# A GRU over 128 steps: the input share computed in blocks, the order of the gates, and two small arrays kept in PSUM

## The edit

The input share is computed in eight blocks of 16 steps. A block's products use four column groups with 32 stationary columns each (16 steps, two batch rows), so that one step's two rows of a group lie in partitions 32j + 2 at and 32j + 2 at + 1. One product with a window of 98 columns of the identity then moves the rows of all four groups to their places; three such products a step replace the twelve. The next block's products are put into steps 1 to 4 of each block, and VectorE adds the bias in steps 6 and 7. The products of a step come in three groups of 64 columns: reset gate, hidden share, update gate. The turned reset gate and the sum inside the tanh are written to PSUM. The sigmoid of the update gate is taken on the 64 columns in PSUM before they are turned, and its result is turned behind the first scan. The biases are loaded as each column group needs them (13 loads instead of 7), and the transposed output of the layer before is stored with the two batch rows side by side.

```diff
+                for j in range(QUADS):
+                    mm = nc.tensor.matmul(m.ps[SLAB * j:SLAB * (j + 1), GI + c % 2, PARTS[part]], m.x3T[:, k, SLAB * c:SLAB * (c + 1)],
+                                          w_in[:, k, j, gates], start=(k == 0), stop=(k == KT - 1),
+                                          tile_position=(0, SLAB * j), skip_group_check=True)
...
             def inject(t):
-                if t >= 2:
-                    pe.wait_ge(z_turned, t - 1)
-                for g, f in ((RH, slice(0, 2)), (Z, 2), (NI, 3)):
-                    for j in range(QUADS):
-                        mm = product(g, t, j, m.ident[:, at::STEPS], gi[:, h, j, f], start=True, stop=(g == NI))
+                for g, f in ((R, slice(0, 1)), (HID, slice(1, 2)), (Z, slice(2, 4))):
+                    mm = nc.tensor.matmul(m.ps[0:REACH, g + t % 2, 0:gi[:, c, f].free_size()], m.ident[:, B * at:B * at + REACH],
+                                          gi[:, c, f], start=True, stop=False, skip_group_check=True)
...
             def gates(t):
-                for g, w_g, done in ((RH, w_rh, rn_ps), (Z, w_z, z_ps)):
+                for g, w_g, done in ((R, w_r, r_ps), (HID, w_h, h_ps), (Z, w_z, z_ps)):
+                    if g == Z:
+                        pe.wait_ge(ni_turned, t + 1)
                     for k in range(KT):
                         for j in range(QUADS):
                             mm = product(g, t, j, state[:, k, :, 1], w_g[:, k, j], start=False, stop=(k == KT - 1))
...
             for t in range(N):
                 gates(t)
+                c, at = divmod(t, STEPS)
+                if c + 1 < BLOCKS and 1 <= at <= 4:
+                    block_share(c + 1, (at - 1) // KT, (at - 1) % KT)
                 if t + 1 < N:
                     inject(t + 1)
-                if t < KT * PIECES:
-                    later_share(t)
...
                 act.wait_ge(r_turned, t + 1)
-                nc.scalar.activation(rz..., r_cols[:, 0:COLS], ACT.Sigmoid).then_inc(pair_s, 1)
-                act.wait_ge(z_turned, t + 1)
-                nc.scalar.activation(z3..., z_cols[:, 0:COLS], ACT.Sigmoid).then_inc(nz_s, 1)
+                nc.scalar.activation(rz..., r_cols(t)[:, 0:COLS], ACT.Sigmoid).then_inc(pair_s, 1)
+                act.wait_ge(z_ps, t + 1)
+                nc.scalar.activation(z_rows, bank(Z, t), ACT.Sigmoid).then_inc(z_rows_s, 1)
                 act.wait_ge(npre_s, t + 1)
...
-                v.transpose(half(1), bank(NI, t)).then_inc(ni_turned, 1)
-                dve.wait_ge(rn_ps, t + 1)
-                v.transpose(spread(r_cols), bank(RH, t)).then_inc(r_turned, 1)
-                v.transpose(half(0), hidden(t)).then_inc(pair_s, 1)
-                dve.wait_ge(z_ps, t + 1)
-                v.transpose(spread(z_cols), bank(Z, t)).then_inc(z_turned, 1)
+                v.transpose(half(1), added(t)).then_inc(ni_turned, 1)
+                c, at = divmod(t, STEPS)
+                if c + 1 < BLOCKS and 6 <= at <= 7:
+                    take_block(c + 1, at - 6)
+                dve.wait_ge(r_ps, t + 1)
+                v.transpose(spread(r_cols(t)), bank(R, t)).then_inc(r_turned, 1)
+                dve.wait_ge(h_ps, t + 1)
+                v.transpose(half(0), bank(HID, t)).then_inc(pair_s, 1)
                 dve.wait_ge(pair_s, 2 * (t + 1))
-                v.tensor_tensor_scan(npre, rz, halves[:, 0:2 * COLS], 0.0, ALU.mult, ALU.add).then_inc(npre_s, 1)
+                v.tensor_tensor_scan(npre(t), rz, halves[:, 0:2 * COLS], 0.0, ALU.mult, ALU.add).then_inc(npre_s, 1)
+                dve.wait_ge(z_rows_s, t + 1)
+                v.transpose(z_cols, z_rows).then_inc(nz_s, 1)
                 dve.wait_ge(nz_s, 2 * (t + 1))
```

More of the change, by code:

```diff
@@ L43 @@
 UNITS = D // QUADS
-HALVES = B
-STEPS = N // HALVES
 SLAB = 32
+STEPS = SLAB // B
+BLOCKS = N // STEPS
 class Chain:
@@ L84, in program @@
         m.x3T = sb("x3T", [P, KT, B * N])
-        m.gi_bias = sb("gi_bias", [P, 2, 3 * D])
+        m.gi_bias = sb("gi_bias", [P, 2, 3 * UNITS])
         m.cond_w = sb("cond_w", [P, KT * 8 * D])
-        m.gi = sb("gi", [P, HALVES, 4 * D])
+        m.gi = sb("gi", [P, BLOCKS, 4 * UNITS])
         m.h0 = sb("h0", [P, B, KT])
@@ L134, in __init__ @@
         self.kz = m.cond_w[:].rearrange("p (u g h t) -> p u g h t", u=2, g=2, h=8)
-        w = Space(m.gi[:].rearrange("p h n -> p (h n)"))
+        w = Space(m.gi[:].rearrange("p c n -> p (c n)"))
         self.qT = w.take(2 * 2 * P).rearrange("p (u g t) -> p u g t", u=2, g=2)
@@ L1230, in _ @@
             h.both(B - 1)
[L1232 to L1235, removed]
+            pool.wait_ge(m.gru_loaded, 16 * GRU_LOADS)
+            nc.gpsimd.tensor_tensor(m.gi_bias[:, 0, 0:2 * UNITS], m.gi_bias[:, 0, 0:2 * UNITS], m.gi_bias[:, 1, 0:2 * UNITS], ALU.add)
+            nc.gpsimd.tensor_copy(m.gi[:].rearrange("p c (g f) -> p c g f", g=4)[:, :, 1],
+                                  m.gi_bias[:, 1, 2 * UNITS:].unsqueeze(1).broadcast_to([P, BLOCKS, UNITS]))
 class Space:
@@ L1605, in copy_x3 @@
         act.wait_ge(s.x3T_ps, c + 1)
-        nc.scalar.activation(m.x3T[:].rearrange("p k (h b t) -> p b k h t", h=HALVES, b=B)[:, c],
-                             bank(s.X3B, 0, D).rearrange("p (k h t) -> p k h t", k=KT, h=HALVES), ACT.Copy).then_inc(s.x3T_s, 1)
+        nc.scalar.activation(m.x3T[:].rearrange("p k (t b) -> p b k t", b=B)[:, c],
+                             bank(s.X3B, 0, D).rearrange("p (k t) -> p k t", k=KT), ACT.Copy).then_inc(s.x3T_s, 1)
     steps = Mem()
@@ L1671, in feed_gpsimd @@
     return steps
+GRU_LOADS = 3 * QUADS + 1
 def load_gru(sp, a, m):
@@ L1678, in load_gru @@
                      a["L3_cond_W_hh"][UNITS * j:UNITS * (j + 1)].rearrange("(k u) n -> u k n", u=SLAB)).then_inc(m.gru_loaded, 16)
-    bih, bhh = a["L3_cond_b_ih"], a["L3_cond_b_hh"]
-    sp.dma_start(m.gi_bias[:, 0], bih.unsqueeze(0).broadcast_to([P, 3 * D])).then_inc(m.gru_loaded, 16)
-    sp.dma_start(m.gi_bias[:, 1], bhh.unsqueeze(0).broadcast_to([P, 3 * D])).then_inc(m.gru_loaded, 16)
+    for i, bias in enumerate((a["L3_cond_b_ih"], a["L3_cond_b_hh"])):
+        quads = bias.rearrange("(g j f) -> j g f", g=3, j=QUADS)
+        for j in range(QUADS):
+            sp.dma_start(m.gi_bias[SLAB * j:SLAB * (j + 1), i].rearrange("p (g f) -> p g f", g=3),
+                         quads[j].unsqueeze(0).broadcast_to([SLAB, 3, UNITS])).then_inc(m.gru_loaded, 16)
     sp.dma_start(m.h0[:], a["stateT"]).then_inc(m.gru_loaded, 16)
@@ L1692, in phase_gru @@
     w = Space(m.work)
-    gi = m.gi[:].rearrange("p h (j g f) -> p h j g f", j=QUADS, g=4)
-    x3T = m.x3T[:].rearrange("p k (h n) -> p k h n", h=HALVES)
+    gi = m.gi[:].rearrange("p c (g f) -> p c g f", g=4)
     states = w.take((N + 2) * STRIDE)
-    r_cols, z_cols = w.take(UNITS), w.take(UNITS)
+    z_rows = w.take(UNITS)
     halves = w.take(2 * UNITS)
     rz = w.take(2 * COLS)
-    z3 = w.take(3 * COLS)
-    npre = w.take(2 * COLS)
+    z3 = w.take(3 * UNITS)
     res = w.take(B * D)
-    names = ("gru_bias gru_gi_ps gru_later_ps gru_gi gru_zeroed gru_first gru_injected gru_rn_ps gru_z_ps gru_ni_turned "
-             "gru_r_turned gru_z_turned gru_r_and_hidden gru_n_and_z gru_npre gru_state gru_back_ps gru_summed gru_stored").split()
@@ L1704, in phase_gru @@
[L1704 to L1710, removed]
+    names = ("gru_bias gru_block_ps gru_gi gru_zeroed gru_first gru_injected gru_r_ps gru_h_ps gru_z_ps gru_ni_turned "
+             "gru_r_turned gru_z_rows gru_n_and_z gru_r_and_hidden gru_npre gru_state gru_back_ps gru_summed gru_stored").split()
@@ L1711, in phase_gru @@
+    (bias_s, block_ps, gi_s, zeroed, set_s, injected, r_ps, h_ps, z_ps, ni_turned,
+     r_turned, z_rows_s, nz_s, pair_s, npre_s, state_s, back_ps, summed, stored) = [sem(x) for x in names]
+    R, HID, Z, GI = 0, 2, 4, 6
+    PARTS = (slice(0, UNITS), slice(UNITS, 3 * UNITS))
+    REACH = SLAB * (QUADS - 1) + B
     bank = lambda g, t: m.ps[:, g + t % 2, 0:UNITS]
-    hidden = lambda t: m.ps[:, RH + t % 2, UNITS:2 * UNITS]
+    r_cols = lambda t: m.ps[:, R + t % 2, UNITS:2 * UNITS]
+    npre = lambda t: m.ps[:, R + t % 2, 2 * UNITS:2 * UNITS + 2 * COLS]
@@ L1714, in phase_gru @@
+    added = lambda t: m.ps[:, Z + t % 2, UNITS:2 * UNITS]
     spread = lambda v: v.rearrange("p (c k) -> p k c", k=KT)
+    z_cols = z3.rearrange("p (c k s) -> p k c s", k=KT, s=3)[:, :, :, 2]
     half = lambda s: halves.rearrange("p (c k s) -> p k c s", k=KT, s=2)[:, :, :, s]
     w_quads = m.w_hh[:].rearrange("p k (g j f) -> p k j g f", g=3, j=QUADS)
-    w_rh, w_z = w_quads[:, :, :, 0:3:2], w_quads[:, :, :, 1]
+    w_r, w_z, w_h = w_quads[:, :, :, 0], w_quads[:, :, :, 1], w_quads[:, :, :, 2]
@@ L1720, in phase_gru @@
+    w_in = m.w_ih[:].rearrange("p k (g j f) -> p k j g f", g=3, j=QUADS)
     triples = lambda t: states[:, STRIDE * (t + 1):STRIDE * (t + 1) + 3 * COLS]
@@ L1725, in _, with block_share, inject @@
         def _(pe):
[L1726 to L1736, removed]
```

(58 more changed lines are left out.)

## The program it belongs to

```python
def cell(h, x):                      # h: [B, 256], 128 steps, one after the other
    gi = x @ W_ih + b_ih
    gh = h @ W_hh + b_hh
    i_r, i_z, i_n = jnp.split(gi, 3, axis=-1)
    h_r, h_z, h_n = jnp.split(gh, 3, axis=-1)
    r = sigmoid(i_r + h_r)
    z = sigmoid(i_z + h_z)
    n = tanh(i_n + r * h_n)
    h_new = (1.0 - z) * n + z * h
x = x + scan of cell over the 128 steps, started from cond_2048
```

## Where the time went without the edit

| what | value |
|---|---|
| time, median of 3 (lowest to highest) | 485.9 us (485.22 to 486.24) |
| span of the profiled execution, slowest core | 483.7 us |
| spans of the 8 cores | 473.2 to 483.7 us |
| TensorE busy | 355.6 us (74%) |
| TensorE weight loads busy | 271.5 us (56%) |
| VectorE busy | 237.0 us (49%) |
| ScalarE busy | 150.8 us (31%) |

### One profiled run, no edit

How to read it: one execution, slowest core, us unless ns; L and a number is a source line. 1 busy time by engine, 2 the same in 40 slices (tenths; PEclk the granted TensorE clock), 3 DMA queues, 4 the chain that set the end, 5 groups by cost and what they waited for, 6 DMA issues and landing times.

```text
span 483.7 us, 18726 instructions; the slowest of 8 cores (473.2 to 483.7 us)
## 1 busy us (share of the span) xinstructions
PE 355.6 (74%) x8412; PEld 271.5 (56%) x8412; DVE 237.0 (49%) x991; ACT 150.8 (31%) x602; POOL 28.7 (6%) x42
## 2 busy tenths in 40 slices
PE   3055999777799999888887666666666666666664
PEld 2012434433679899787576555555555555555553
DVE  3464443654433334331455655555555555555554
ACT  1002235366323223412232332333323323323332
POOL 8200000000011001120000000000000000000000
PEclk9555557979999999998899999999999999999998
DMA  2423619996000000000000000000000000000000
GB/s 69 118 80 91 210 57 281 332 283 193 1 1 1 2 1 1 1 1 0 3 5 4 3 4 5 4 4 4 4 4 5 4 3 4 5 3 4 5 4 24
DMA packets 12294, 22.12 MB, mean 46 GB/s; under 512 B 2450, under 2 KB 9590, under 8 KB 11958
## 3 DMA queue, kind: packets, MB, share of 16 engines
q1 hardware_dynamic: 11904, 20.82, 14.0%
q10 hardware_dynamic: 310, 0.10, 0.1%
HBM read 19.43 MB, written 1.44 MB: 43 GB/s over the span
## 4 chain that ended last, share of the span: by engine, by line
DVE 19%; PE 19%; ACT 11%; issue 3%; DVEq 0%
PE ps L1739 18%; DVE work L1824 7%; ACT work L1788 5%; ACT work L1790 5%; DVE work L1833 5%; DVE work L1825 5%; DVE work L1827 2%; PE ps L1730 1%; PE ps L1779 0%; DVE gi L1809 0%; DVE work L1840 0%; PE ps L1736 0%; DVEq L1723 0%; DVE ps L1819 0%
## 5 line engine op out<-in xcount | busy, mean ns | idle before, releaser
L1739 PE MATMUL ps<-w_hh,work 128*2 128x128 f32 (+1 forms) x4096 | 108.0, 246 | 72.8 <-DVE work L1833 72.8
L1739 PEld LDWEIGHTS ps<-w_hh,work 128*2 128x2 f32 x4096 | 82.6, 85 | 98.1 <-DVE work L1833 96.5
L1739 PE MATMUL ps<-gi,ident 128*2 128x64 f32 (+1 forms) x3072 | 80.3, 237 | 0.8 <-DVE ps L1819 0.8
L1786 ACT ACTIVATE work<-work 128x4 f32<-128x4 f32 x128 | 26.5, 207 | 163.5 <-DVE work L1824 163.5
L1824 DVE STREAM_TRANSPOSE work<-ps 128x64 f32<-128x64 f32 x128 | 32.3, 252 | 68.2 <-PE ps L1739 68.0
L1739 PEld LDWEIGHTS ps<-gi,ident 128*2 128x2 f32 x3072 | 62.0, 85 | 2.4 <-DVE ps L1819 1.2
L1833 DVE TENSOR_TENSOR_SCAN work<-work 128x12 f32<-128x12 f32 x128 | 23.4, 183 | 35.2 <-ACT work L1790 35.2
L1822 DVE STREAM_TRANSPOSE work<-ps 128x64 f32<-128x64 f32 x128 | 35.9, 280 | 0.7 <-PE ps L1739 0.7
L1825 DVE STREAM_TRANSPOSE work<-ps 128x64 f32<-128x64 f32 x128 | 33.6, 262 | 0.0
L904 DVE TENSOR_REDUCE cols<-ps 128x2 f32<-128x512 f32 x32 | 21.2, 688 | 24.5 <-PE ps L401 24.0
L401 PE MATMUL ps<-ring 75*128 75x256 bf16 x64 | 18.5, 413 | 18.5 <-DMA ring<-k_scratch 17.2
(11 more groups left out here) (188 smaller groups left out, 417.1 us busy)
## 6 DMA issues: line engine op xcount, KB each, us to landing
big<-in_L_cond_qkv_w SPq DMA_DIRECT2D x1, 6144.0 KB, 24.4
ring<-in_L_cond_out_w SPq DMA_DIRECT2D x1, 2048.0 KB, 29.3
ring<-in_L_cond_ffn_w SPq DMA_DIRECT2D x2, 1024.0 KB, 23.0
cond_w<-in_L_cond_ada_w SPq DMA_DIRECT2D x1, 1536.0 KB, 6.9
ring<-q_scratch SPq DMA_DIRECT2D x4, 288.0 KB
ring<-k_scratch SPq DMA_DIRECT2D x4, 288.0 KB
k_scratch<-work SPq DMA_DIRECT2D x4, 192.0 KB, 6.3
w_qkv<-in_L_cond_W_qkv SPq DMA_DIRECT2D x1, 768.0 KB, 7.6
```

The lines of the kernel that those rows point to most:

```text
L1739: return nc.tensor.matmul(m.ps[SLAB * j:SLAB * j + B, g + t % 2, 0:w.free_size()], state, w, tile_position=(0, SLAB * j), skip_group_check ...
L1786: nc.scalar.activation(rz.rearrange("p (c s) -> p c s", s=2)[:, :, 1], r_cols[:, 0:COLS], ACT.Sigmoid).then_inc(pair_s, 1)
```

## On the chip

Run time went down by 3.9%.

The changed kernel took 467.0 us (466.2 to 467.8) beside 485.9 us (485.2 to 486.2) of the kernel before in the same rounds: ratio 0.9605, 95% interval 0.9582 to 0.9628. One further execution of the kernel before, at 500.8 us, fell in a slower state of the chip and is left out. The forecast was 455, with a range of 448 to 464: faster, but by 19 us instead of 31.

The account below looks back on a forecast made before the run. The prediction took the loop's closed chain of waits, 1.90 us a step, as the bound. A step of 1.68 to 1.70 us saves 27 us in 128 steps: 485.9 - 27 - 3.5 gives 455, 8 times in 10 between 448 and 464.

Parts of the forecast that it names:

- the time up to the tanh: In each step: reset gate's result 0.45 us after the products' start, first scan near 1.17, tanh near 1.22 instead of 1.44.
- the turn of the update gate fits beside the tanh: At a step's end: this turn adds no time, and 0.46 us stay from the tanh to the next products.
- the start: Ahead of the loop: 4.53 us of wide products become 32 records, 0.66 us or twice that at the slower clock; 3 us less.
- TensorE's slack: Inside the loop: the next block's products lie in TensorE's idle time and add nothing to a step.
- the rival: Copying products in each step take 275 ns per record, 1.65 us behind 0.66; step 2.3 us, kernel 535 us; slower 0.04.
- a sum that left something out: In each step: three copying products, 6 records of 0.12 us, take 0.7 us behind 0.66 of gates, ending before the state.

## Afterwards

### Why the prediction was right on the sign and too large on the size

**The main cause.** The kernel went from 485.9 to 467.0 us because the products of the reset gate now come alone and first: VectorE starts 0.47 us after the first product of a step instead of 0.68, and the step, a closed chain, takes 1.74 us instead of 1.90. With VectorE's turn of the reset gate made to wait for the hidden share as well, and all else as changed, the step took 1.95 us and the kernel 492.1. A second part of the change is what makes this possible. Splitting the products brings 32 more records of products and weight loads a step, and three wide copying products in place of twelve small ones take 36 away. With the small ones put back the changed kernel took 507.0 us, and the kernel before with the products split and the reset gate first, the twelve small ones kept, 505.7 us. In both TensorE got 70.5 to 70.8 records a us (14,102 and 14,163 in 200 us) and stood idle in between for nothing that the profile shows, each time at the border of a block of 256 records; the changed kernel needs 63.7 and the kernel before 59.1.

**Right: the time up to the tanh.** The forecast had the reset gate's result after 0.45 us, and the tanh after 1.22. The product group measured 0.45, and in the run without the update gate's turn the tanh began 1.24 us after the products (331.37 - 330.13), 1.69 us a step, where 1.68 to 1.70 were forecast. The way there was another one: the forecast let the first scan follow the reset gate's sigmoid, but in the trace it followed the turn of the hidden share, which took 298 ns and ended 0.05 us behind that sigmoid (352.05 against 352.00 on core 2). That the two lie so close is luck.

**Wrong: "the turn of the update gate fits beside the tanh".** This is the term that was mis-sized. The forecast gave the turn no time of its own and let the tanh end last; with the 208 ns of the old turn that would have held. The new one took 294 ns with every third place as its target, and ended 0.06 us after the tanh (352.54 against 352.48). With the turn left out the kernel took 460.0 us instead of 467.0: about 7 of the 12 us by which the forecast was off. About half of the 86 ns between them goes with the old turn's place: it ran right behind two other turns, and in the kernel before with the products split, where it began after a wait, the same turn took 251 ns. Whether the stride of the target or the source in SBUF makes the rest was not tried.

**Wrong in size: the start.** The forecast's text had some 3 us and its sum 3.5, less work ahead of the loop. From the stage's first product to the first state's scan 2.1 us were saved (7.40 to 5.26): VectorE's clearing of PSUM now ends 0.47 us behind those products, and the first step's own products ran at the slower clock. Of these 2.1 us, 1.0 was given back in the next step, which took 2.74 us: the granted clock was 0.50 up to 239.6 us, where the kernel before, after 4.5 us of unbroken wide products, had 0.99 to 1.00 from 235.2 us on. The Trainium skill, in "TensorE: Matmul & The Clock Gate", section "Part 1: The HAM clock gate", describes the gate between 1.2 and 2.4 GHz as following how busy TensorE has been; these rows agree. I had counted the slower clock for the products ahead of the loop and not for the first steps, in which TensorE bounds the chain (1.38, 1.39 and 1.34 us for pieces that later take 0.74 and 0.85).

**Missed: long steps.** The forecast put the block products inside the loop into TensorE's slack. Steps that hold them mostly take 1.75 to 1.76 us, since TensorE's own pieces then sum to 1.70 to 1.81 us (0.85 + 0.11 or 0.22 + 0.74), and a few take up to 2.20. Together they cost 0.9 us. Half of that is one step of 2.20 us at the end of a block's products, in which the last two gate products came after 0.21 us of the same idle time as in the slow kernels (330.57 to 330.77): such steps hand on 124 records in 1.75 us, 71 a us, so the changed kernel touches that limit too, once on four of its eight cores. The account of the loop is 127 x 0.16 = 20.3 us, less 1.0 and 0.9: 18.4 us, as measured (241.3 to 222.9). With 2.1 us ahead of it this is 20.5 us; the stage began 1.3 us later on the slowest core of the one profile than on that of the other, which leaves the 19 us.

**Right: the rival did not happen.** The forecast's way to a slower kernel was that full-width copying products don't overlap with their weight loads. Six records took 0.74 us, beside 0.7 in the forecast. TensorE's busy share of 85% does not bound a step; in ordinary steps it waits for the state.

**Right by a sum that left something out.** I gave no thought to the number of instructions. It was the strongest danger to this idea, and that the change lies on the safe side of it is owed to the three wide products, which I had entered only as work in TensorE's slack. The split alone lost 19 us (505.7 against 487.0 in that series), with the three wide products it gains 19. The wide products without the split were not tried.

**No share: PSUM.** With the turned reset gate and the sum inside the tanh back in SBUF the kernel took 466.2 us. Reads by ScalarE grow from 175 to 207 ns there, and nothing waits for them.

**Open.** The stalls stand at the borders of blocks of 256 records and end 2.1 to 3.0 us after an instruction packet's start, however long they last; that speaks for the delivery of the blocks as what holds TensorE. Why a block takes its time is open: stalls one block apart ended 3.45 to 4.03 us after one another, 63 to 74 records a us.

### What to carry to other kernels

In a loop whose steps depend on one another, put first and alone the product that the longest tail waits for, and then work out every engine's row from there: an operation moved behind another on the same engine is free only if it ends before the one it is to hide beside, by its own measured duration and not that of its old form. Splitting a product costs instructions even where it costs no time: count records a us on the engine's queue, in the fullest steps and not only in the mean, and look for idle time with the releaser "issue". TensorE's busy share of 85% came with the faster kernel, and 73% with the one held up by stalls: the share alone told neither.

### What the runs showed of the hardware

- In two kernels TensorE got 70.5 and 70.8 records a us in the mean of 200 us and stood still in between; kernels with 59.1 and 63.7 had no stalls but single ones of 0.2 to 0.4 us. The instruction queue carried one packet of 16.4 KB with every 255 to 258 records, and the stalls stood 256 records or a multiple apart. The Trainium skill, in "Runtime: NRT & Kernel Launch", section "Instruction fetch mechanics", says that blocks of 256 instructions are fetched over the sequencer's own queue, and that the cost of crossing into the next is mostly hidden. The first agrees with the packets and the places of the stalls. The second agrees with the loops at 59 and 64 records a us; where 144 records a step were wanted, 33.8 us of idle time stood open in one run at these borders.
- A second wait ahead of an operation of VectorE cost 0.05 to 0.07 us a step even where its semaphore had long been set: without the update gate's turn the kernel took 469.8 us with two waits ahead of the last scan, 460.0 with one. With one wait the scan began 0.02 us after the tanh's end, with two 0.09.
- A sigmoid on 128x64 elements in PSUM took 224 ns, one on 128x4 there 175, and one on 128x4 in SBUF 207: taking the update gate's sigmoid ahead of the turn cost ScalarE 17 ns a step.
- A turn of 64 columns from PSUM to SBUF by VectorE took 208 ns right behind two other turns and 251 ns after a wait, with the same operands (the kernel before, and the same with the products split).
